# Transposing transfers for half of the second norm's rows, and later loads in the own steps

## The diff under test

Three things are moved. The turned rows of chunks 0 to 3 of the second norm come from four transposing transfers of SyncE's queue instead of TensorE and ScalarE; chunks 4 to 7 stay with TensorE. In own steps 1 to 7 the weight pieces, and in steps 1 to 4 of the first group the 1 MB row loads, are issued after the Q of the step before has been turned. The fifth ahead chunk is loaded one V piece sooner, its moments and norm come before the decays of V, and its turn comes before the V projection of the fourth.

```diff
 # SyncE
             if n == 4:
-                e.wait_ge(s("wv_landed1"), 16)
+                e.wait_ge(s("wv_landed0"), 16)
 ...
+        for t in range(4):
+            e.wait_ge(s("ln2_normed"), t + 1)
+            e.dma_start_transpose(out=xln[:, :].rearrange("p (k t) -> p k t", t=T)[:, :, t * 128:(t + 1) * 128],
+                                  in_=xn2[t % 2][:, :]).then_inc(s(f"sum_turned{t % 2}"), 16)
 # GpSimd, own steps
-                load_next(g, 8 + m)
+                if m == 0:
+                    load_next(g, 8)
 ...
                 if 8 * g + m:
                     e.wait_ge(s("qk_placed"), 32 * (8 * g + m))
+                if m:
+                    load_next(g, 8 + m)
                 rotate(turn_own(g, m, 1), own(g, m, 2), qtok)
 # TensorE, ahead steps
-                if g == 0 and p > 3:
+                if g == 0:
                     turn_normed("ln1", p + 1, xn[(p + 1) % 2])
                 project(ahead(g, p, 1), ...)
-                if g == 0 and p == 3:
-                    turn_normed("ln1", 4, xn[0])
 # TensorE, output projection and first gate
-                if t and n == 2:
+                if t > 4 and n == 2:
                     turn_normed("ln2", t - 1, xn2[(t - 1) % 2])
 ...
-        e.wait_ge(s("ln2_placed"), 8)
+        e.wait_ge(s("sum_turned0"), 32)
+        e.wait_ge(s("sum_turned1"), 32)
 ...
         turn_normed("ln2", 7, xn2[1])
-        e.wait_ge(s("ln2_placed"), 16)
+        e.wait_ge(s("ln2_placed"), 8)
 # ScalarE
+        root("ln1", 4)
         e.wait_ge(s("state_mm"), 1)
         pass_part(ahead(0, 2, 0), ktok[0])
-        root("ln1", 4)
 ...
-                if g == 0 and m < 5:
-                    load_x(11 + m)
 ...
                 pass_part(own(g, m, 0), ktok[m % 2])
+                if g == 0 and 1 <= m < 5:
+                    e.wait_ge(s("qk_placed"), 32 * m)
+                if g == 0 and m < 5:
+                    load_x(11 + m)
 ...
-            place_normed("ln2", t, xln, t)
+            if t >= 4:
+                place_normed("ln2", t, xln, t)
 # VectorE
-            if n >= 2:
-                e.wait_ge(s(f"{tag}_turned"), 2 * n - 2)
+            if n >= 2 and tag == "ln1":
+                e.wait_ge(s("ln1_turned"), 2 * n - 2)
+            elif 2 <= n < 6:
+                e.wait_ge(s(f"sum_turned{n % 2}"), 16 * (n // 2))
+            elif n >= 6:
+                e.wait_ge(s("ln2_turned"), 2 * n - 10)
 ...
         rotary_products(turn_ahead(0, 2), ahead(0, 2, 0), cosp, sinp, 2)
+        measure_x(4)
+        norm_x(4)
         decay_v_ahead(0, 0)
         decay_v_ahead(0, 1)
         update_state(0, 0)
         decay_v_ahead(0, 2)
         update_state(0, 1)
-        measure_x(4)
-        norm_x(4)
```

More of the change, by code:

```diff
@@ L572, in turn_normed @@
             e.wait_ge(s(f"{tag}_normed"), n + 1)
+            turned = n if tag == "ln1" else n - 4
             for half in range(2):
-                if n:
-                    e.wait_ge(s(f"{tag}_placed"), 2 * n - 1 + half)
+                if turned:
+                    e.wait_ge(s(f"{tag}_placed"), 2 * turned - 1 + half)
                 for k in range(8):
@@ L801, in place_normed @@
             for half in range(2):
-                e.wait_ge(s(f"{tag}_turned"), 2 * n + half + 1)
+                e.wait_ge(s(f"{tag}_turned"), 2 * (n if tag == "ln1" else n - 4) + half + 1)
                 e.activation(out=dst[:, :].rearrange("p (k t) -> p k t", t=T)[:, 8 * half:8 * half + 8, tc * 128:(tc + 1) * 128],
```

## The computation

```python
x = x + attn(layernorm(x))                 # x: 4 x 2048 x 2048, f32
x = x + ffn(layernorm(x))

def attn(x):                               # 16 heads of 128
    q, k, v = x @ Wq, x @ Wk, x @ Wv
    q, k = rotary(q), rotary(k)
    # per chunk of 128 rows, with a decay r per head, kv carried from chunk to chunk:
    #   out = (q * q_decay) @ kv + ((q @ k.T) * dmask) @ v
    #   kv  = r**128 * kv + (k * k_decay).T @ v
    return rms_norm(out) @ Wo

def ffn(x):                                # hidden 8192
    h = silu(x @ W1.T) * (x @ W3.T)
    return fwht(h) @ W2.T                  # normalized Walsh-Hadamard transform
```

## Baseline

| what | before |
|---|---|
| time, median of 3 runs | 2133.44 us (2132.74 to 2135.16) |
| the profiled execution's own time | 2136.75 us |
| its span on the slowest core (core 7) | 2135.2 us |
| spans of the eight cores | 2123.3 to 2135.2 us |
| TensorE matmuls busy | 2086.3 us, 98% of the span |
| VectorE, ScalarE, GpSimd busy | 814.5, 243.2, 269.5 us |
| chain that ended last | PE 93%, DMA 4%, DVE 2%, issue 1% |

### Its profile

One profiled execution on the slowest core, in us unless ns is written; L12 is line 12 of the kernel. 1 busy time (PEld: TensorE's weight loads), 2 busy tenths in 40 slices (PEclk: granted clock), 3 DMA queues, 4 the chain that ended last, 5 costly groups with the idle time before them and its releaser, 6 DMA issues.

```text
span 2135.2 us, 28033 instructions; the slowest of 8 cores (2123.3 to 2135.2 us)
## 1 busy us (share of the span) xinstructions
PE 2086.3 (98%) x10352; PEld 973.9 (46%) x10352; DVE 814.5 (38%) x1305; ACT 243.2 (11%) x370; POOL 269.5 (13%) x476
## 2 busy tenths in 40 slices
PE   5889999999999999999999999999999999999999
PEld 2445444444444444444444444444444434444444
DVE  4655334243355421221412134413322593343432
ACT  2222010010011121111111111111111000000000
POOL 1223323333330000000000000000000000000000
PEclk9999999999999999999999999999999999999999
DMA  9763712615544644444444444444444654566662
GB/s 215 186 131 65 136 30 57 111 34 94 94 83 124 196 129 76 73 74 75 75 73 74 75 74 74 73 76 74 75 73 76 187 179 154 181 172 212 174 211 79
DMA packets 114275, 236.26 MB, mean 111 GB/s; under 512 B 59104, under 2 KB 59232, under 8 KB 110048
## 3 DMA queue, kind: packets, MB, share of 16 engines
q0 software_dynamic: 27648, 100.68, 28.6%
q1 hardware_dynamic: 73824, 93.35, 15.2%
q10 hardware_dynamic: 12672, 40.46, 5.8%
HBM read 305.74 MB, written 16.78 MB: 151 GB/s over the span
## 4 chain that ended last, share of the span: by engine, by line
PE 93%; DMA 4%; DVE 2%; issue 1%; POOL 0%; ACT 0%; DVEq 0%; ACTq 0%; SPq 0%; POOLq 0%
PE pP L557 28%; PE pl L741 20%; PE pg L732 20%; PE p L748 19%; DMA slotB<-wv_t 2%; DMA qkT<-qtok 1%; PE pX L577 1%; PE pg L720 1%; PE pg L719 1%; PE pA L613 1%; DMA w2land<-w_t 0%; PE pS L586 0%; DVE xln L1133 0%; DVE mom L931 0%; PE pg L696 0%
## 5 line engine op out<-in xcount | busy, mean ns | idle before, releaser
L741 PE MATMUL pl<-xln,wb 128*128 128x512 bf16 x2016 | 445.4, 379 | 0.0
L732 PE MATMUL pg<-xln,wb 128*128 128x512 bf16 x2016 | 445.4, 379 | 0.0
L748 PE MATMUL p<-wb,hid 128*128 128x512 bf16 x1856 | 402.5, 379 | 4.2 <-DVE xln L1133 4.2
L1144 DVE TENSOR_TENSOR htmp<-gsil,pl 128x1024 bf16<-128x1024 bf16 x64 | 78.2, 1222 | 652.2 <-PE pl L741 640.2
L741 PEld LDWEIGHTS pl<-xln,wb 128*128 128x128 bf16 x2016 | 197.3, 98 | 237.9
L732 PEld LDWEIGHTS pg<-xln,wb 128*128 128x128 bf16 x2016 | 197.3, 98 | 237.8
L748 PEld LDWEIGHTS p<-wb,hid 128*128 128x128 bf16 x1856 | 181.0, 98 | 225.3 <-issue 8.4
L1132 DVE TENSOR_TENSOR wb<-w2land 128x512 bf16<-128x512 f32 x128 | 88.4, 691 | 182.4 <-PE p L748 166.4
L908 ACT ACTIVATE gsil<-pg 128x1024 bf16<-128x1024 f32 x64 | 65.6, 1025 | 771.0 <-PE pg L732 771.0
L1112 DVE TENSOR_TENSOR hid<-hid 128x1024 bf16<-128x1024 bf16 x160 | 110.3, 690 | 9.7
L1113 DVE TENSOR_TENSOR hid<-hid 128x1024 bf16<-128x1024 bf16 x160 | 109.7, 685 | 0.0
(11 more groups left out here) (104 smaller groups left out, 1672.0 us busy)
## 6 DMA issues: line engine op xcount, KB each, us to landing
wb<-w_t POOLq DMA_DIRECT2D x128, 512.0 KB, 5.1
w2land<-w_t SPq DMA_DIRECT2D x128, 512.0 KB, 4.4
xland<-xa SPq DMA_DIRECT2D x8, 1024.0 KB, 13.3
xs<-x ACTq DMA_DIRECT2D x8, 1024.0 KB, 6.3
xp_s<-xs ACTq DMA_DIRECT2D x8, 1024.0 KB, 4.4
xland<-x ACTq DMA_DIRECT2D x6, 1024.0 KB, 6.4
xlna<-wo_t POOLq DMA_DIRECT2D x8, 512.0 KB, 5.5
xln<-xp_s ACTq DMA_DIRECT2D x16, 256.0 KB, 13.0
```

What stands on the lines that cost most here:

```text
L732: mm = e.matmul(pg[par][:, HALF[half]], wb1[par][:, k * 128:(k + 1) * 128], xln[:, col(k, half)], start=(k == 0), stop=(k == 15))
L741: mm = e.matmul(pl[par][:, HALF[half]], wb3[par][:, k * 128:(k + 1) * 128], xln[:, col(k, half)], start=(k == 0), stop=(k == 15))
L748: return e.matmul(p8[tc][:, :], hid[:, hs:hs + 128], w2_tile(mblk, d, p), start=(at == 0), stop=(at == 63))
L1144: e.tensor_mul(htmp[par][:, :], gsil[par][:, :], pl[par][:, :]).then_inc(s("gated"), 1)
```

## On the chip

The kernel now needs 0.67% less time.

The changed kernel takes 2120.1 and 2120.4 us, the kernel before 2132.7 to 2135.2 us (median of four 2133.9); the ratio is 0.9933, with a 95% interval of 0.9913 to 0.9953. It is faster by 13 to 14 us.

The account below looks back on a forecast made before the run. TensorE, busy for 98% of the span, was taken to set the time. Gains of 11 (own steps), 4 (fifth chunk) and 4.5 us (output projection) sum to 19.5 us, from 2133.4 to about 2114 us, range 2106 to 2125.

Parts of the forecast that it names:

- the three places: Where TensorE idles, runs slowed or does movable work: first head group's own steps, fifth chunk, output projection; 11, 4, 4.5 us.
- the fifth chunk: Its K projection waits 4.80 us, then takes 6.21 instead of 3.62 us; of 7.4 us lost, 4 counted as gained.
- the output projection: Four turns of 0.89 us and a 1.64 us wait leave TensorE: 5.2 us, of which 4.5 counted.
- the own steps: First head group: K projections 19.18 and 17.30 us apart against 12.15; of 12.2 us lost, 11 counted as gained.
- the waits for the turned Q: Own steps' scores wait for Q behind 1 MB and 512 KB loads; with both behind, Q lands in 2.5 us.
- The strongest way to the other side: Wide transfers some 30 us each, fourth chunk about 35 us late for gate, near 2153 us; slower by over 0.2%: 0.07.

## Afterwards

### Why the forecast was right, and which terms were mis-sized

The forecast was 2114 us with a range of 2106 to 2125; the kernel takes 2120 us. The direction and the three places were right. The sum, 19.5 us, was too large: the measured stages give 14.7 us in the mean of the cores and 16.9 us from the slowest core of one trace to that of the other (core 7 before, core 1 after), and the times give 13.7 us. On these slowest cores the fifth chunk fell 3.5 us short of its term and the output projection 1.6 us; the own steps gave 1.2 us more than theirs, and a place that was not counted gave 1.3 us. The other 3 us or so are no term of the sum: the forecast started from a median of 2133.4 us, but read its losses from a traced execution that took 2136.75 us.

**The main cause, the waits for the turned Q: right in mechanism.** The loads issued ahead of Q held it up, and this is the main cause of the gain. With the later loads alone the kernel took 2128.2 us, 11.3 us under the kernel before on the same chip (2139.5 us), and the three steps from the second to the fifth own K projection took 36.4 us on every core, as in the changed kernel, against 39.7 to 48.6 us before. Q's transfer landed 8.8 us after its issue before (mean of the cores) and lands 2.8 us after it now; the score can bear some 4.7 us (in the changed kernel Q is issued at 113.76 and the score starts, unhindered, at 118.42). With the changed kernel's row loads alone put back, Q lands after 5.8 us and these steps lose 1.5 us; with its weight pieces alone put back, 6.4 us and 1.9 us. The two together cost 7.7 us, much more than the sum, in keeping with a slack of 1.9 us (4.7 less 2.8) that covers the first part of any delay.

**Its size was read from the slowest core.** I counted 11 of the 12.2 us that core 7 lost. That core does gain 12.2 us, but the cores lost 3.3 to 12.2 us here, 7.7 in the mean, and a core that lost little here cannot gain more. For the time of the slowest core the term was about right, since the later loads alone gave 11.3 us, some 1.6 of them in a place that I had not counted; for a usual core it was too large, and one core's trace doesn't show that.

**The fifth chunk: the step that failed.** Of the 7.4 us lost there I counted 4 as gained, leaving some 3 us for the earlier load's share of the DMA and for the norm ahead of the decays. Up to the second own K projection the change gains 1.1 us in the mean. The wait for the placed chunk (4.8 us) and the slow matmuls behind it are gone, but the waits for V weights rose from 2.4 to 5.5 us (means), matmuls between them run slowly, and the decays, which now stand behind the norm, add up to 0.9 us. DMA is full there in both kernels: its busy share is 1.03 from 41 to 52 us. With a quarter of that load's bytes the stage took 107.6 us, against 111.7 us with all of them on the same chip, so the bytes cost about 4 us. With the load moved back behind the second V piece the waits for V fell to 3.0 us, but the stage rose to 114.3 us, since VectorE then waited 7.6 us for the row with the decays behind it (core 5). The new order pays either way, with V or with the decays.

The early load also bought less than it could. The norm of the fifth chunk, as VectorE runs it, first in the changed kernel (core 1), then with the load moved back (core 5):

```profile
55.27 1.35 DVE L955 TENSOR_SCALAR xn<-xland,mv,rstd 128x2048 bf16<-128x2048 f32 x1 [6.10 <-ACT rstd L805]
```

```profile
56.65 1.34 DVE L955 TENSOR_SCALAR xn<-xland,mv,rstd 128x2048 bf16<-128x2048 f32 x1 [0.91 <-ACT rstd L805]
```

In the changed kernel the row is there at 46 us, some 6 us sooner than with the load moved back, but the norm starts only 2 us sooner (means of the cores, 53.9 and 55.9 us). It waits for ScalarE, which computes the chunk's scale only after it has placed the fourth chunk, and that chunk is turned by TensorE behind the delayed V pieces. A load at a time between the two, or the scale ahead of the placing, was not run.

**The output projection: nearly right.** I counted 4.5 us for four turns and a wait that leave TensorE; the stage gains 4.3 us in the mean, and the kernel before with the transposing transfers alone took 3.7 us less. The wide transfers land in 5.4 to 14.1 us on the slowest core, 6.2 in the median, where I had about 10; nothing waits for them. Four cores gain 4.6 to 4.9 us here; the others wait 0.5 to 2.3 us for the second row of x loaded again, which lands 8.7 us after its issue on core 1, where it took 6.8 us on core 7 before. The third row's load, which ScalarE used to issue after placing the first turned chunk, now follows 1.6 us behind the second. That is not the whole reason: with the later loads alone the second row took 7.8 to 8.3 us on four cores, though the third row's load came 11 us or more behind it. What delays it stays open.

**Left out of the forecast.** The weight pieces move in all four groups, not only in the first. In the third group's last step a piece of Wo stood ahead of Q on every core; its going behind Q is worth 1.6 us. With the weight pieces alone put back in the changed kernel that loss was back: this stage took 490.0 us, against 488.2.

**The strongest way to the other side**, wide transfers of 30 us each and a late gate, did not come: in the changed kernel the longest was 15.2 us over all cores, and the gate waited for none.

The slow matmuls behind a wait are the clock. Busy time by windows (window, length, TensorE busy, weight loads, VectorE, ScalarE, GpSimd, granted clock, DMA share, GB/s), before and after:

```profile
112.00:123.70 11.70, 7.07 (x33) 3.04 (x31) 4.11 (x9) 1.76 (x5) 2.27 (x5) 0.90 0.60 147
123.70:127.50 3.80, 3.71 (x24) 2.71 (x25) 3.15 (x4) 1.94 (x2) 0.00 (x0) 0.50 0.16 35
```

```profile
41.00:51.90 10.90, 8.46 (x24) 3.04 (x25) 5.55 (x10) 0.50 (x2) 0.00 (x0) 0.69 1.03 261
112.00:123.70 11.70, 11.70 (x80) 6.28 (x79) 7.52 (x15) 3.58 (x7) 2.59 (x5) 1.00 0.51 135
```

Before, TensorE idled 4.7 us ahead of 123.8 us and then ran at 0.50, which is 1.2 GHz, while it was busy. After the change it never stops there and stays at 1.00, 2.4 GHz. In the start it now idles 2.7 and 2.3 us between V pieces, where it idled 1.1 and 1.0 us before, and the clock falls to 0.69 in the mean of that window, where it was 1.00 before. Here a wait moved was a slow stretch moved with it.

### What to carry to other kernels

A small transfer that the critical engine needs soon should be issued ahead of large ones on other queues, and the large ones tied to its landing: here that turned landings of 7.6 to 9.8 us into 2.7 to 3.1 us, and TensorE waits for none of the later loads in the changed kernel. Where DMA is full, loading something sooner takes the time from what stands beside it; price the bytes, and look whether the work behind the load can start sooner at all. And read the cost of a wait on every core before you sum it up: the slowest core of one profile shows the largest loss, not the usual one, and the execution that was traced need not be the median one.

### What the runs showed of the hardware

In the first own step the delay of a small transfer did not go by the bytes beside it. Alone, Q's 128 KB landed in 2.8 us; beside 1 MB on ScalarE's queue in 5.8 us; beside 512 KB on GpSimd's queue in 6.4 us; beside both in 8.8 us (means of eight cores): about 3 us for each further queue. The Trainium skill, "DMA: Bandwidth & Descriptors", section "Queues, rings and completion order", says that a DMA engine goes round the queues that have work, one packet at a time. The landings of this step agree with that. The runs do not separate it from other reasons, such as the time of issue (the row load some 1.0 us ahead of Q, the weight piece 0.2 us), and the number of queues does not settle the delay: in the second own step of the kernel before, with the row load 1.0 us ahead of Q and the weight piece 2.4 us behind it on every core, Q landed in 4.9 to 5.1 us on five cores and in 7.6 to 8.8 us on three.

The wide transposing transfers, 512 KB each, landed in 5.4 us at the least and 6.2 us in the median on the slowest core, where plain 512 KB weight pieces of the feed-forward part land in 5.1 us in the median. The Trainium skill, "Advanced Engine Details and Errata", section "X-Bar Transpose (TRN2)", calls them as fast as regular transfers. This trace agrees for the quickest of them; for the others, up to 14.1 us, it does not part the transfer from the traffic beside it.
